# A recommendation model's embedding fetch: a second and third tile of the last block fetched row by row, and smaller last chunks

**Profile.** One profiled execution on the slowest core, in us unless ns is written; L12 is line 12 of the kernel. 1 busy time (PEld: TensorE's weight loads), 2 busy tenths in 40 slices (PEclk: granted clock), 3 DMA queues, 4 the chain that ended last, 5 costly groups with the idle time before them and its releaser, 6 DMA issues.

```text
span 519.9 us, 10622 instructions
## 1 busy us (share of the span) xinstructions
PE 360.9 (69%) x1888; PEld 302.9 (58%) x1888; DVE 283.5 (55%) x1137; ACT 89.2 (17%) x382; POOL 379.5 (73%) x407
## 2 busy tenths in 40 slices
PE   2677877667776666857657776667757667776784
PEld 1465756555665656747556664656647556565663
DVE  5156544657346475554666456474564666446474
ACT  1111111211201121011111111121121111111153
POOL 6777777777777777777777777777777777777760
PEclk9999957768677586877778687685876868676697
DMA  4222222222222222222222222222222222222210
GB/s 113 57 54 59 55 55 58 53 61 54 58 54 54 60 54 59 54 55 59 55 57 55 54 59 55 57 54 55 59 54 56 55 54 59 55 57 54 51 51 1
DMA packets 19514, 29.03 MB, mean 56 GB/s; under 512 B 10703, under 2 KB 12880, under 8 KB 19425
## 3 DMA queue, kind: packets, MB, share of 16 engines
q0 software_dynamic: 12832, 26.31, 20.0%
q1 hardware_dynamic: 4926, 1.62, 1.4%
q10 hardware_dynamic: 1680, 0.43, 0.4%
HBM read 28.31 MB, written 0.01 MB: 54 GB/s over the span
## 4 chain that ended last, share of the span: by engine, by line
ACTq 32%; PE 25%; DVE 14%; issue 13%; ACT 7%; POOL 6%; DMA 2%; POOLq 0%
ACTq L308 28%; DVE dots L420 12%; PE p_wide L513 11%; PE top_bank L547 10%; POOL gathered L265 6%; ACT vecs L284 6%; ACTq L305 4%; PE t_bank L498 2%; PE bottom_bank L478 2%; DMA gathered<-in_emb,rows 2%; DVE dots L427 1%; ACTq L282 0%; PE top_bank L555 0%; ACT prob L297 0%; DVE dots L448 0%
## 5 line engine op out<-in xcount | busy, mean ns | idle before, releaser
L265 POOL DMA_INDIRECT gathered<-in_emb,rows x401 | 378.8, 945 | 124.2 <-issue 116.9
L420 DVE COPY dots<-p_wide 26x56 f32<-26x56 f32 x992 | 242.4, 244 | 153.5 <-PE p_wide L513 140.4
L513 PE MATMUL p_wide<-vecs 128*128 128x104 f32 x992 | 173.7, 346 | 42.9 <-ACT vecs L284 42.9
L513 PEld LDWEIGHTS p_wide<-vecs 128*128 128x128 f32 x992 | 161.6, 255 | 55.8 <-issue 48.9
L284 ACT COPY vecs<-t_bank 128x494 f32<-128x494 f32 (+4 forms) x323 | 76.2, 303 | 420.3 <-PE t_bank L498 271.1
L498 PE MATMUL t_bank<-ident,gathered 128*128 128x128 f32 x401 | 104.1, 358 | 60.7 <-DMA gathered<-in_emb,rows 49.0
L498 PEld LDWEIGHTS t_bank<-ident,gathered 128*128 128x128 f32 x401 | 65.5, 182 | 88.9 <-DMA gathered<-in_emb,rows 66.0
L547 PE MATMUL top_bank<-dots,tw_pair 128*128 128x128 f32 x224 | 50.9, 416 | 46.8 <-DVE dots L420 40.5
L547 PEld LDWEIGHTS top_bank<-dots,tw_pair 128*128 128x128 f32 x224 | 46.2, 313 | 51.9 <-DVE dots L420 44.9
L407 DVE TENSOR_SCALAR top<-top_bank,square_sb 128x128 f32<-128x128 f32 x16 | 5.6, 351 | 52.3 <-PE top_bank L547 52.3
L478 PE MATMUL bottom_bank<-hidden,square_sb 128*128 128x128 f32 x64 | 16.0, 401 | 0.0
(11 more groups left out here) (27 smaller groups left out, 41.0 us busy)
## 6 DMA issues: line engine op xcount, KB each, us to landing
direct<-in_emb SPq DMA_DIRECT2D x1080, 0.5 KB
direct<-in_emb ACTq DMA_DIRECT2D x840, 0.5 KB
gathered<-in_emb,rows POOLq DMA_INDIRECT x401, 2.8
tw_pair<-in_pair_weights SPq DMA_DIRECT2D x1, 448.0 KB, 4.4
direct_at<-direct_byte SPq DMA_DIRECT2D x15, 0.5 KB, 3.7
square_sb<-in_square SPq DMA_DIRECT2D x1, 227.5 KB, 3.0
index_sb<-in_index SPq DMA_DIRECT2D x1, 195.0 KB, 3.1
first_sb<-in_first SPq DMA_DIRECT2D x1, 117.0 KB
```

Of the source, the lines that this page charges most:

```text
L265: nc.gpsimd.indirect_dma_start(gathered[:, par, k, :], None, table, bass.IndirectOffsetOnAxis(rows[:, b * GATHERS + k:b * GATHERS + k + 1] ...
L420: last = nc.vector.tensor_copy(to, at)
L513: last = nc.tensor.matmul(p_wide[m][:, cols:cols + QUADS * FIELDS], four.rearrange("p j f -> p (j f)"), four[:, :, 1:VECS], start=True, st ...
```

**Starting point.**

| | us |
|---|---|
| median of 3 runs | 521.98 (520.92 to 523.86) |
| profiled execution, own time | 521.89 |
| its span | 519.9 |
| GpSimd busy, gathers (401) | 378.8 |
| idle of GpSimd before gathers | 124.2, of which 116.9 in issue |
| TensorE busy | 360.9 |
| VectorE busy | 283.5 |
| ScalarE busy | 89.2 |

**Task.**

```python
h = jax.nn.relu(dense_x @ bw1 + bb1)
x_bottom = jax.nn.relu(h @ bw2 + bb2)
sparse_embs = emb_tables[field_idx, sparse_x]
combined = jnp.concatenate([x_bottom[:, None, :], sparse_embs], axis=1)
interactions = jnp.einsum('bfd,bgd->bfg', combined, combined)
x_int = interactions[:, rows, cols]          # upper triangle, k=1
x_final = jnp.concatenate([x_bottom, x_int], axis=-1)
t = jax.nn.relu(x_final @ tw1 + tb1)
t = jax.nn.relu(t @ tw2 + tb2)
return jax.nn.sigmoid(t @ tw3 + tb3)
```

**Patch.** The last block has two tiles more that GpSimd does not gather (11 and 12). Tile 11 is fetched by SyncE in 16 slices of 8 rows, one slice per pair; tile 12 is a sixteenth turn of row fetches, 92 rows by SyncE and 36 by ScalarE, during the last pair. In the other turns SyncE fetches 64 rows and ScalarE 64, in parts of 12, 12, 12 (even block), 12, 16 (odd block); ScalarE's first copy of the odd block now stands ahead of its part. The columns of addresses are turned into rows by both queues, seven of them by ScalarE. The last block's tiles are transposed as 0-3, 4-5, 11-12, 6-7, 8, 9, 10, with products issued in seven steps, and its copies into `dots` are divided 3 to 1 between VectorE and ScalarE (2 to 2 in the last group). A helper `last_transposes` waits for the three kinds of tile.

```diff
-SP_ROWS = 72
-SP_LOAD = 24
-ACT_LOAD = 8
 DIRECT = 0
+SLICE = 8
+SP_ROWS, SP_LOADS = 64, (32, 32)
+ACT_LOADS = (12, 12, 12, 12, 16)
+END_SP_ROWS, END_SP_LOADS = 92, (32, 32, 28)
+END_ACT_LOADS = (12, 12, 12)
...
-    t_last = [(0, 4), (4, 8), (8, 10), (10, 12), (12, GATHERS)]
-    p_last = [(0, 4), (4, 8), (8, 12), (12, 14), (14, 16)]
+    t_last = [(0, 4), (4, 6), (GATHERS - 2, GATHERS), (6, 8), (8, 9), (9, 10), (10, 11)]
+    p_last = [(0, 4), (4, 7), (14, 16), (7, 11), (11, 14)]
+    p_steps = [(0, 0, 0, 4), (1, 1, 4, 7), (2, 2, 14, 16), (3, 3, 7, 9), (4, 3, 9, 11), (5, 4, 11, 12), (6, 4, 12, 14)]
...
-    TURNS = PAIRS - 1
+    assert all(g1 - g0 <= per_bank for g0, g1 in p_last)
+    TURNS = PAIRS
...
+        sliced = sb("sliced", [P, EMB])
...
+            b = m % 4
+            return p_wide[b // 2][:, BANK * (b % 2):BANK * (b % 2 + 1)]
...
             sp.wait_ge(s_direct_byte, 1)
-            with nc.allow_non_contiguous_dma("one column of 128 addresses becomes one row"):
+            with nc.allow_non_contiguous_dma("a column of 128 addresses becomes a row"):
                 sp.dma_start(direct_at[:, 0, :], direct_byte[:, 0:1]).then_inc(s_direct_first, 16)
-                for t in range(1, TURNS):
-                    sp.dma_start(direct_at[:, t, :], direct_byte[:, t:t + 1]).then_inc(s_direct_at, 16)
-
-            def direct_rows(turn, half, name, reuse):
-
-                if reuse:
+                sp.dma_start(direct_at[:, TURNS, :], direct_byte[:, TURNS:TURNS + 1]).then_inc(s_direct_first, 16)
+
+            def direct_rows(turn, half, loads):
+
+                if turn >= 2:
                     sp.wait_ge(s_trans, NT * (2 * turn - 1) + 1)
-                    sp.nop(nofuse=True)
-                for r0 in range(0, SP_ROWS, SP_LOAD):
+                r0 = 0
+                for count in loads:
                     with ExitStack() as held:
-                        regs = [held.enter_context(sp.register(f"{name}{half}_{r0 + k}")) for k in range(SP_LOAD)]
-                        sp.load(regs, direct_at[:, bass.ds(turn, 1), r0:r0 + SP_LOAD].rearrange("a t p -> a (t p)"))
-                        for k in range(SP_LOAD):
+                        regs = [held.enter_context(sp.register(f"direct{turn}_{r0 + k}")) for k in range(count)]
+                        sp.load(regs, direct_at[:, turn, r0:r0 + count])
+                        for k in range(count):
                             at = sp.snap(regs[k], donate=True, min_val=0, max_val=(FIELDS * VOCAB - 1) * ROW_BYTES)
                             sp.dma_start(direct[r0 + k:r0 + k + 1, half, :].bitcast(U8),
                                          table_bytes[bass.ds(at, ROW_BYTES)].rearrange("(a n) -> a n", a=1)
                                          ).then_inc(s_direct_sp[half], 16)
-
-            sp.wait_ge(s_direct_first, 16)
-            direct_rows(0, 1, "sp_first", False)
-            sp.wait_ge(s_direct_at, 16 * (TURNS - 1))
-            direct_rows(1, 0, "sp_second", False)
-            with sp.Fori(1, PAIRS // 2 - 1) as u:
-                direct_rows(2 * u, 1, "sp_loop", True)
-                direct_rows(2 * u + 1, 0, "sp_loop", True)
-            direct_rows(TURNS - 1, 1, "sp_last", True)
+                    r0 += count
+
+            def sliced_rows(turn):
+
+                r0 = SLICE * turn
+                with ExitStack() as held:
+                    regs = [held.enter_context(sp.register(f"sliced{r0 + k}")) for k in range(SLICE)]
+                    sp.load(regs, direct_at[:, TURNS, r0:r0 + SLICE])
+                    for k in range(SLICE):
+                        at = sp.snap(regs[k], donate=True, min_val=0, max_val=(FIELDS * VOCAB - 1) * ROW_BYTES)
+                        sp.dma_start(sliced[r0 + k:r0 + k + 1, :].bitcast(U8),
+                                     table_bytes[bass.ds(at, ROW_BYTES)].rearrange("(a n) -> a n", a=1)
+                                     ).then_inc(s_sliced, 16)
+
+            sp.wait_ge(s_direct_first, 32)
+            direct_rows(0, 1, SP_LOADS)
+            with nc.allow_non_contiguous_dma("columns of 128 addresses become rows"):
+                for t in range(TURNS // 2, TURNS):
+                    sp.dma_start(direct_at[:, t, :], direct_byte[:, t:t + 1]).then_inc(s_direct_more, 16)
+            sliced_rows(0)
+            sp.wait_ge(s_direct_at, 16 * (TURNS // 2 - 1))
+            sp.wait_ge(s_direct_more, 16 * (TURNS // 2))
+            for turn in range(1, TURNS - 1):
+                direct_rows(turn, (turn + 1) % 2, SP_LOADS)
+                sliced_rows(turn)
+            sliced_rows(TURNS - 1)
+            direct_rows(TURNS - 1, 0, END_SP_LOADS)
...
+                fetched = (DIRECT, GATHERS - 2, GATHERS - 1) if i == PAIRS - 1 else (DIRECT,)
+                gather_block(2 * i + 1, 1, True, [k for k in range(GATHERS) if k not in fetched])
...
             def last_kept(m):
 
                 act.wait_ge(s_prod, NP * B_LAST + m + 1)
-                for to, at in last_pieces(m, range(QUADS // 2, QUADS)):
+                for to, at in last_pieces(m, range(2, QUADS) if m == 4 else range(3, QUADS)):
                     last = nc.scalar.copy(to, at)
                 last.then_inc(s_dots_a, 1)
...
-            def ahead(i, half, part, first):
-
-                r0 = SP_ROWS + ACT_LOAD * part
+            def ahead(i, half, part, first=False, loads=ACT_LOADS, sp_rows=SP_ROWS):
+
+                count, r0 = loads[part], sp_rows + sum(loads[:part])
                 with ExitStack() as held:
-                    regs = [held.enter_context(act.register(f"ahead{half}_{r0 + k}_{first}")) for k in range(ACT_LOAD)]
-                    act.load(regs, direct_at[:, bass.ds(i, 1), r0:r0 + ACT_LOAD].rearrange("a t p -> a (t p)"))
-                    for k in range(ACT_LOAD):
+                    regs = [held.enter_context(act.register(f"ahead{half}_{r0 + k}_{first}_{sp_rows}"))
+                            for k in range(count)]
+                    act.load(regs, direct_at[:, bass.ds(i, 1), r0:r0 + count].rearrange("a t p -> a (t p)"))
+                    for k in range(count):
                         at = act.snap(regs[k], donate=True, min_val=0, max_val=(FIELDS * VOCAB - 1) * ROW_BYTES)
...
                     act.wait_ge(s_prod, NP * (2 * i))
+                vectors(2 * i + 1, 1, 0)
                 ahead(i, half, 3, first)
-                vectors(2 * i + 1, 1, 0)
+                vectors(2 * i + 1, 1, 1)
                 ahead(i, half, 4, first)
-                vectors(2 * i + 1, 1, 1)
-                ahead(i, half, 5, first)
                 vectors(2 * i + 1, 1, 2)
-                ahead(i, half, 6, first)
                 vectors(2 * i + 1, 1, 3)
 
-            def last_pair(i):
+            def last_pair(i, half):
 
                 act.wait_ge(s_prod, NP * (2 * i - 1))
                 for c in range(NT):
                     vectors(2 * i, 0, c)
+                    if c < len(END_ACT_LOADS):
+                        ahead(i, half, c, False, END_ACT_LOADS, END_SP_ROWS)
                 probability(i - 1)
                 act.wait_ge(s_prod, NP * (2 * i))
                 vectors(2 * i + 1, 1, 0, t_last)
-                for c in range(1, len(t_last)):
-                    vectors(2 * i + 1, 1, c, t_last)
-                    last_kept(c - 1)
-                last_kept(len(t_last) - 1)
-
+                vectors(2 * i + 1, 1, 1, t_last)
+                vectors(2 * i + 1, 1, 2, t_last)
+                last_kept(0)
+                vectors(2 * i + 1, 1, 3, t_last)
+                last_kept(1)
+                vectors(2 * i + 1, 1, 4, t_last)
+                last_kept(2)
+                vectors(2 * i + 1, 1, 5, t_last)
+                vectors(2 * i + 1, 1, 6, t_last)
+                last_kept(3)
+                last_kept(4)
...
+            act.wait_ge(s_direct_byte, 1)
+            with nc.allow_non_contiguous_dma("columns of 128 addresses become rows"):
+                for t in range(1, TURNS // 2):
+                    act.dma_start(direct_at[:, t, :], direct_byte[:, t:t + 1]).then_inc(s_direct_at, 16)
...
                 dve.wait_ge(s_prod, NP * B_LAST + m + 1)
-                for to, at in last_pieces(m, range(QUADS // 2)):
+                for to, at in last_pieces(m, range(2) if m == 4 else range(3)):
                     last = nc.vector.tensor_copy(to, at)
                 last.then_inc(s_dots_v, 1)
...
-            def last_products(m):
-
-                g0, g1 = p_last[m]
-                pe.wait_ge(s_vecs, NT * B_LAST + m + 1)
-                if m < 2 * NP:
+            def last_transposes(c):
+
+                if c >= 2:
+                    pe.wait_ge(s_vecs, NT * B_LAST + c - 1)
+                else:
+                    pe.wait_ge(s_vecs, NT * (B_LAST - 1) + c + NT - 1)
+                k0, k1 = t_last[c]
+                for k in range(k0, k1):
+                    at = gathered[:, 1, k, :]
+                    if k == DIRECT:
```

(84 more changed lines are left out.)

**Forecast.** The prediction took VectorE's copies, not the gathers, to bound the kernel's end. Its terms, +3.2 for more copies, +0.8 for last-pair fetches and -0.7 for steady pairs, sum to +3.3 us: 525.3 us, range 521.8 to 528.8 us.

**Outcome.** Slower: a run takes 2.5% more time than it did.

The change makes the kernel slower: 535.13 us (534.25 to 536.5) against 522.87 us (520.92 to 523.86), ratio 1.025, 95% interval 1.0226 to 1.0273. The profiled execution took 534.25 us with a span of 532.2 us, 12.3 us more than before. Forecast were 525.3 us and a range up to 528.8 us: the direction was right, the size was not.

What follows compares the result with a forecast made beforehand.

Steps and rivals of the forecast that it cites:

- the steady pairs were to give 0.7 us back: Steady pairs: products wait 1.29 us for a copy in ScalarE's queue; three parts instead of five give back 0.7 us in all.
- VectorE's 16 more copies: Last block: VectorE takes 56 copies in place of 40 at 0.20 us each, 3.2 us more on the path.
- The fetches in the last pair: Last pair: ScalarE issues 12 rows ahead of the copy of block 30's last chunk; products 2.2 us later, costing 0.8 us.
- Off the path, as forecast: Kernel's end: two gathers fewer, 1.25 us each, let GpSimd end 2.5 us sooner, off the path.
- SyncE's last 92 rows: Last pair: they take 35.5 us from near 467 us, land near 504 us, cost nothing unless started 5 us later.
- The strongest way to the other side: Block-30 copies come 5 us or more forward, absorbing 16 extra copies: about 519.5 us; faster by over 0.5% had chance 0.1.

**Why the prediction was right in direction and far too small.**

**The main cause.** ScalarE's new steady schedule of row fetches (64 a pair, in parts of 12, 12, 12, 12, 16, in place of 56 in parts of 8) lengthens each of the 14 steady pairs of blocks from 31.28 to 31.75 us. Put alone into the kernel before, it gave 31.73 us a pair and 527.47 us against 522.26 us, with VectorE's last copies for block 30 (the even block of the last pair) starting at 503.78 us, where the fully changed kernel starts them at 503.80 us and the old one at 496.30 us. With the old schedule put back into the changed kernel, the pairs were back at 31.25 us. In the profiled executions the schedule is 7.5 of 12.3 us: 6.7 us in the 14 pairs, 0.7 us ahead of them. Between medians it alone gave 5.2 us (2.1 to 7.8 us by the interval); its profiled execution was the longest of four, so that 7.5 us is near the upper end. The rest, there, is VectorE's 3.3 us of longer copies and 1.8 us of pause at the end.

**The step that failed: the steady pairs were to give 0.7 us back.** The prediction counted 40 fetches on the path in both kernels, in fewer parts, and so a small gain; the pairs cost 6.7 us. ScalarE did finish the pair's last copy, that of the odd block's fourth chunk, sooner (in pair 14 18.46 us after the copy of the even block's third chunk, against 18.87 us before). But the products that need it did not follow: they started 19.20 us after it, against 18.92 us; the mean over the 14 pairs is 19.30 against 19.17 us, 1.8 us in all. The copy of the odd block's third chunk now comes late too, right ahead of the fourth, and it frees the bank for the next block's first four transposes, which TensorE does in order ahead of the products. Once in each of the 14 pairs TensorE waited there for ScalarE, 47.3 us in all; before, it did not wait there for a copy. The prediction looked only at who waits for the last copy, not at who waits for the one before it. That this order alone is the fault is not shown: with the products put ahead of those transposes that stretch gained only 0.11 us a pair, the rest of the pair grew, and the kernel took 568.57 us.

Nor do the runs tell whether the number of fetches, the length of the parts or their place costs the time. With parts of 14, 14, 12, 12, 12 that stretch fell from 19.30 to 18.20 us, but gaps of 0.95 and 2.7 us ahead of the parts of 14 and the longer parts held the even block's third-chunk copy back, and the kernel took 559.81 us.

**What the prediction left out: TensorE's clock.** The larger part of the loss, 0.34 of the 0.47 us a pair, or 4.8 of 6.7 us, stands where the work is unchanged: 0.22 us from the start of those products to the top layers, 0.12 us from there to the next third-chunk copy.
**VectorE's 16 more copies: right.** VectorE was to take 56 of the last block's copies in place of 40, for 3.2 us; they took 11.30 us in place of 8.03 us. With the copies divided evenly between VectorE and ScalarE again the kernel took 531.41 us, 3.7 us less than the change, and the copies took 8.04 us.

**The fetches in the last pair: right mechanism, too small.** Twelve fetches ahead of the copy of block 30's last chunk were to make VectorE pause 0.8 us; it paused 1.8 us. The part took 4.20 us for the 3.9 us assumed, behind a gap of 0.36 us. Counted from VectorE's start on block 30, the products behind it came 2.45 us later (3.26 against 0.81 us) for 2.2 us forecast, a figure for which the prediction gives no working; and they took 2.61 us in place of 1.93 us, which it left out. That this part is the whole cause of the pause is argued: moving it to longer, earlier parts held the same copy back further, and the pause grew to 5.1 us.

**Off the path, as forecast.** GpSimd ended its gathers 2.6 us sooner for no gain. SyncE's last 92 rows took 34.28 us (35.5 us forecast) but began at 475.78 us, not near 467 us, and ended at 510.06 us, still ahead of VectorE's need at 513.85 us. The margin is real, though: with 80 rows a pair on SyncE they began 30 us later and held TensorE up for 34.8 us.

**The strongest way to the other side** in the prediction supposed that a lighter odd half would bring VectorE's copies forward by 5 us; they went back 7.5 us.

**What to carry to other kernels.**

An engine that both copies and issues transfers has a chain of copies, and each of them has a waiter: before moving transfers between copies, ask for every copy, not the last alone, which bank it frees and what stands behind the waiter in its own queue. Where a loop's period already equals the pace of its slowest supplier (31.28 us a pair here, against 25 gathers at 1.25 us, 31.2 us), an estimate should count no gain from shorter parts elsewhere, but count the loss where a part grows (31.75 us, with 16 waits of TensorE for gathers in place of 68). And if one engine copies until the end without a pause, count its instructions: 16 copies of 0.20 us more were 3.3 us more.

**What the runs showed of the hardware that was not expected.**

The cost of a part of row fetches is not its fetches alone. The gap between a copy and the first fetch behind it was 0.2 to 0.6 us for nearly all parts of 8, 0.4 to 0.5 us for nearly all parts of 12 in the changed kernel, and 0.6 to 0.7 us for 16. With two parts of 14 in a pair it was 0.9 to 1.0 us ahead of the first and 2.7 us ahead of the second, in every pair, and with two parts of 18 in the last pair 1.1 and 3.6 us. So length alone does not set it: two equal parts of one kernel differ by 1.7 us. Between copy and fetch stands the load of as many addresses into registers. Why the second part is so much dearer stays open; no run measured the load by itself.

One fetch takes ScalarE 3.88 us / 12 = 0.32 us and SyncE 34.28 us / 92 = 0.37 us. The Trainium skill, "DMA: Bandwidth & Descriptors", section "Issuing engines are not separate DMA queues", says that issuing from several engines saves only the time on the sequencer, which it calls usually small relative to the DMA. Here that time is large: 64 fetches of 512 bytes take ScalarE over 20 us of a pair of 31.75 us. Its copies wait for the issuing: in pair 14 the part of 16 ended at 482.25 + 5.08 = 487.33 us, and the copy behind it began at 487.43 us.
